# Running the dense parts of layers 2 and 3, one batch half at a time, inside the attention periods of the other half

## The edit

Layers 2 and 3 become one list of 16 items for one pipeline (`a1`): items 0 to 7 are layer 2, items 8 to 15 layer 3. Period p scores item p, takes maxima of item p+1 and prepares the context of item p+2. The dense work between the layers is cut into two halves of four batches, `e2a` (batches 0 to 3, after item 3) and `e2b` (after item 7); each is a "guest" (`Half`) whose steps are placed by hand-written tables in periods 4 to 6 and 8 to 10, next to the attention's steps. `e3a` and `e3b` are the ends of layer 3: some of `e3a` in periods 12 and 15, the rest and `e3b` in period 16, after the last attention. `Own`, `d_mid["L2"]` and layer 1 stay at full width.

```diff
-        class Heads:
+        class Attention:
+GUESTS = {'e2a': {...
+         ('pe', 4): 'proj:M0.2 e.mean:K0 e.var:M0.4 e.rep:K1 u0:S6 u1:S8 y:PV4 o.mean:PV5 o.var:V2',
+         ('pe', 5): 'o.rep:OT qk:T2 val:K0 max0:PV3 max1:PV3 max2:PV3 max3:PV3 turn:M2.4 sc00:V1 sc01:V1 sc10:PV5 '
+                    'sc11:PV5 at0:PV5 sc20:PV5 sc21:PV5 at1:PV5 sc30:PV5 sc31:PV5 at2:PV5 at3:MTa',
+         ('pe', 6): 'own:M0.0 m.mean:S2 m.var:PV1 m.rep:PV2 q:S7',
+         ('dve', 4): 'e.x:M0.2 e.xc:M0.2 e.sq:M0.2 e.vs:M0.4 e.xh:M0.6 e.scaled:M0.6 e.shifted:M1.0 in0:M1.6 in1:M2.1 '
+                     'h0:M2.3 h1:M2.4 gated:M2.7 x:maxall o.xc:part1 o.sq:part1',
+         ('pool', 5): 'o.rs:hat2 q.r:hat2 q.1:hat2 b00:hat2 q.2:hat2 b10:hat2 b20:hat2 clear2:k2.2',
+         ('sp', 5): 'q0:load q1:load q2:load k0:load k1:load k2:load shift:s2.1',
+         ('sp', 6): 'm0:s2.1 m1:s2.1 m2:s2.1'},
...
+ 'e2b': {...
+         ('pe', 10): 'sc00:OT sc01:OT sc10:OT sc11:OT at0:OT sc20:OT sc21:OT at1:OT sc30:OT sc31:OT at2:OT at3:OT '
+                     'own:S1 m.mean:M0.2 m.var:K2 m.rep:M0.5 q:M0.7',
...
+        halves = [Half(tag, h, longs, ending, l, follow, GUESTS.get(tag, {}))
+                  for tag, h, ending, l, follow in (("e2a", 0, "3", "L2", "L3"), ("e2b", 1, "7", "L2", "L3"),
+                                                    ("e3a", 0, "11", "L3", None), ("e3b", 1, "15", "L3", None))]
```

`name:step` in a table means: this guest step comes right behind that step of the attention. The ring banks of all products are written out in a table (`BANKS`). The core of a half:

```diff
+            def own_sum(self, pe, n):
...
+                for i, left in enumerate((own_values[n], own_ones)):
+                    at = (2 * i + n % 2) * LQ
+                    for a in range(OWN_ROWS):
+                        for t in range(4):
+                            last = pe.matmul(ps[t * GW:(t + 1) * GW, at:at + LQ], left[:, t if i == 0 else 0, a, :],
+                                             probs[:, a, t, :], start=(a == 0), stop=(a == OWN_ROWS - 1),
+                                             skip_group_check=True)
...
+            def scalar(self, act):
+                        yield self.done("act", act.activation(self.lift[:, j, :], self.ps(f"u{i}")[:, j % 2 * HT:(j % 2 + 1) * HT],
+                                                              ACT.Identity, bias=vec(nm["b1"], j)), f"u{j}")
...
+            def pool_queries(self, pool, t, s):
+                yield self.done("pool", pool.tensor_tensor(x, x, parts[:, 0, :], ALU.subtract), f"{t}.r")
+                yield self.done("pool", pool.tensor_copy(parts[:, 1, :], x), f"{t}.1")
```

```diff
-                        sp.dma_start(qstack[slot_rows(slot), 0:PAIRS * B * QB]
...
+                        for h in range(2):
+                            sp.dma_start(half_queries(rows.start, rows.stop, h, rows.step),
```

More of the change, by code:

```diff
@@ L128, in after @@
         return self.names.index(name) + 1
[L131 to L168, removed]
@@ L171, in wait_steps, with wait_all @@
[L171 to L191, removed]
+def wait_all(eng, *needs):
+    most = {}
+    for ticks, value in needs:
+        most[ticks] = max(most.get(ticks, 0), value)
+    for ticks, value in most.items():
+        eng.wait_ge(ticks.sem, value)
@@ L462, in ring_read, with guest, at, after @@
+            def guest(self, n):
+                tag, step = n[1:].split(".", 1)
+                return self.guests[tag], step
+            def at(self, eng, i, name):
+                return self.ticks[eng], self.ticks[eng].after(f"{i}.{name}")
+            def after(self, eng, i, name):
+                ticks, value = self.at(eng, i, name)
+                return ticks.sem, value
+            def free(self, key):
+                last = self.before[key]
                 if last is None:
                     return []
-                return [self.at(*self.reader[last[0]], last[1] - lead)]
@@ new lines, in free, with loads, context_T, run @@
+                i, n = last.split(".", 1)
+                eng, name = self.taker[n]
+                return [self.at(eng, int(i), name)]
+            def loads(self, i):
+                return sum(k % 2 == i % 2 and self.items[k][0].hat == self.items[i][0].hat for k in range(i + 1))
+            def context_T(self, i):
+                u = i % 2
+                return ctxT_sb[:, :] if self.items[i][0].hat else nat_sb[:, u, :, :].rearrange("p c k -> p (c k)")[:, 0:S]
+            def run(self, eng, engine, p, only=None, beside=None):
+                step = {"pe": self.pe_step, "act": self.act_step, "dve": self.dve_step, "pool": self.pool_step,
+                        "sp": self.sp_step}[eng]
+                for n in self.order[eng, p]:
+                    if n[0] == "@":
+                        g, name = self.guest(n)
+                        g.advance(eng, name)
+                    elif only is None or only(n):
+                        i = p + self.lead(n)
+                        ins = step(engine, n, i, i % 2, i // 2, *self.items[i])
+                        if eng != "sp":
+                            self.ticks[eng].done(ins, f"{i}.{n}")
+                        if beside:
+                            beside(n, p)
@@ L1684, in _ @@
+            keep_busy(pe, 2)
+            pe.wait_ge(d.dve.sem, d.dve.after("ln.xh"))
+            d.product(pe, "q", [(w(NAMES["L2"]["q"]), xh_t)])
+            keep_busy(pe, 2)
+            pe.wait_ge(d.dve.sem, d.dve.after("q"))
+            pe.wait_ge(loaded_w3, 16)
+            a1.run("pe", pe, -1, only=lambda name: name[0] in "VM")
+            for p in a1.periods():
+                a1.run("pe", pe, p)
         @block.scalar
         def _(act):
+            for g in halves:
+                g.begin("act", act)
@@ L1822, in _ @@
                 statistics(n)
-            a0.later("dve", dve, beside=later_statistics)
+            for p in a0.periods(-1):
+                a0.run("dve", dve, p, beside=later_statistics)
             d = d1
@@ L1916 @@
+            for p in a1.periods(-1):
+                a1.run("dve", dve, p)
 def kernel(**inputs):
```

1466 lines of the change are left out of this document (904 added, 562 removed), and 33 rows, old and new, of tables (EARLY_L3, GUESTS, WEIGHTS).

## The computation

```
q, k, v  = split(modulate(ln(x)) @ W_qkv + b_qkv)          # own attention, 16 heads of 8 features
x        = x + gate_a * (softmax(q k^T / sqrt(8)) v @ W_proj + b_proj)
q_c      = ln(x) @ W_qc + b_qc                             # cross-attention to 1500 context rows
k_c, v_c = split(ln(context) @ W_kvc + b_kvc)              # layer 3: context without ln
x        = x + softmax(q_c k_c^T / sqrt(8)) v_c @ W_cproj + b_cproj
x        = x + gate_m * (gelu(modulate(ln(x)) @ W1 + b1) @ W2 + b2)
```

## The kernel as it stood

| | |
|---|---|
| three runs, us | 942.44, 942.62, 946.31; median 942.62 |
| span of the profiled execution, first to last instruction | 938.1 us |
| what the median has beyond that span | 4.5 us |
| busy of the span | PE 830.9 (89%), DVE 608.9 (65%), ACT 493.2 (53%), POOL 380.5 (41%) |
| mean granted TensorE clock | 0.956 of 2.4 GHz |

### Profiler output for the unedited kernel

How to read it: one execution, slowest core, us unless ns; L and a number is a source line. 1 busy time by engine, 2 the same in 40 slices (tenths; PEclk the granted TensorE clock), 3 DMA queues, 4 the chain that set the end, 5 groups by cost and what they waited for, 6 DMA issues and landing times.

```text
span 938.1 us, 22783 instructions
## 1 busy us (share of the span) xinstructions
PE 830.9 (89%) x9500; PEld 535.1 (57%) x9500; DVE 608.9 (65%) x1282; ACT 493.2 (53%) x741; POOL 380.5 (41%) x490
## 2 busy tenths in 40 slices
PE   6669999998899886768999999888786899999986
PEld 4346677775656343534777776544452466666653
DVE  7967787777132763747777777535375677777825
ACT  8357677775422203334777776521431566776541
POOL 7666666640005017354666662011314333333000
PEclk9799999999999998987999999999887799999999
DMA  7994445349443004355444433010517244443100
GB/s 201 240 215 133 133 128 137 101 118 326 163 135 80 17 13 143 88 130 127 133 131 121 133 95 88 2 67 7 138 47 187 73 137 138 138 138 101 45 2 10
DMA packets 76838, 106.89 MB, mean 114 GB/s; under 512 B 9370, under 2 KB 70426, under 8 KB 76480
## 3 DMA queue, kind: packets, MB, share of 16 engines
q1 hardware_dynamic: 76160, 104.81, 40.8%
q10 hardware_dynamic: 576, 0.63, 0.3%
HBM read 41.56 MB, written 0.23 MB: 45 GB/s over the span
## 4 chain that ended last, share of the span: by engine, by line
PE 60%; DVE 20%; issue 9%; POOL 5%; ACT 4%; DMA 1%; SPq 1%; DVEq 0%; POOLq 0%; ACTq 0%
PE ring_ps L531 12%; PE oacc_ps L557 11%; PE score_ps L545 10%; PE ring_ps L515 6%; PE ring_ps L508 6%; DVE max_sb L660 5%; PE ring_ps L1190 3%; DVE tok L959 3%; PE ring_ps L500 2%; ACT prob_sb L634 2%; PE oacc_ps L324 1%; PE ring_ps L521 1%; PE score_ps L1037 1%; DVE bn_tmp L1775 1%; POOL kstack L1529 1%
## 5 line engine op out<-in xcount | busy, mean ns | idle before, releaser
L660 DVE TENSOR_REDUCE max_sb<-ring_ps 128x1 f32<-128x500 f32 x576 | 365.5, 673 | 127.2 <-PE ring_ps L531 125.2
L634 ACT ACTIVATE prob_sb<-score_ps 125x896 f32<-125x896 f32 x288 | 255.3, 919 | 89.7 <-PE score_ps L545 89.5
L531 PE MATMUL ring_ps<-kstack,qstack 128*128 128x500 bf16 x576 | 205.3, 399 | 24.9 <-DVE max_sb L660 8.7
L545 PEld LDWEIGHTS score_ps<-qstack,kstack 128*128 128x128 bf16 (+1 forms) x2304 | 136.9, 102 | 48.4 <-ACT prob_sb L634 11.8
L545 PE MATMUL score_ps<-qstack,kstack 128*128 128x112 bf16 (+1 forms) x2304 | 157.8, 215 | 7.1 <-ACT prob_sb L634 5.4
L738 POOL TENSOR_TENSOR key_sb<-key_sb,part_sb 128x500 f32<-128x500 f32 x72 | 81.9, 1137 | 198.7 <-ACT key_sb L616 198.1
L557 PE MATMUL oacc_ps<-prob_sb,val_sb 125*32 125x168 f32 (+1 forms) x3456 | 139.5, 294 | 1.5 <-ACT prob_sb L634 1.4
L557 PEld LDWEIGHTS oacc_ps<-prob_sb,val_sb 125*32 125x32 f32 x3456 | 97.5, 109 | 48.5 <-issue 20.2
L531 PEld LDWEIGHTS ring_ps<-kstack,qstack 128*128 128x128 bf16 x576 | 51.0, 98 | 99.0 <-issue 50.1
L1234 POOL TENSOR_TENSOR tok_rstd<-tok_var,minus_half 112x4 f32<-112x4 f32 x8 | 8.2, 1021 | 196.2 <-DVE tok_var L1248 196.1
L744 POOL TENSOR_TENSOR part_sb<-key_sb,part_sb 128x500 bf16<-128x500 f32 x72 | 81.9, 1137 | 5.8
(11 more groups left out here) (226 smaller groups left out, 979.5 us busy)
## 6 DMA issues: line engine op xcount, KB each, us to landing
kstack<-part_sb SPq DMA_DIRECT2D x432, 125.0 KB, 2.4
nat_sb<-ctx_nat SPq DMA_DIRECT2D x20, 672.0 KB
qstack<-qpart_sb SPq DMA_DIRECT2D x30, 224.0 KB, 3.6
nat_sb<-ctx_T SPq DMA_DIRECT2D x8, 750.0 KB, 4.9
w_sb<-ctx_nat SPq DMA_DIRECT2D x5, 672.0 KB
w_sb<-weights SPq DMA_DIRECT2D x1, 3268.5 KB, 14.3
kstack<-ctx_T SPq DMA_DIRECT2D x4, 750.0 KB, 10.5
nat_sb<-ctx_nat SPq DMA_DIRECT2D x20, 78.0 KB
```

What stands on the lines that cost most here:

```text
L531: last = pe.matmul(ps[:, 0:KB], queries(p, n, D), kstack[:, u, p, j * KB:(j + 1) * KB], start=True, stop=True)
L545: last = pe.matmul(score_ps[0:window(c), c % 2, p // 4, at:at + 2 * LQ], kstack[:, u, p, c * CK:c * CK + window(c)], queries(p, n), start= ...
L634: ins = act.activation(dst, score_ps[0:CK, c % 2, :, 0:HALF], ACT.Exp)
L660: ins = dve.tensor_reduce(max_sb[:, p, j:j + 1], ring_ps[:, self.bank[name], 0:KB], AX.X, ALU.max)
```

## Measured

New time over old: 0.9391, so faster.

The changed kernel took 885.94 us (median of 881.34, 883.98, 887.91 and 888.77), the kernel before 942.53 beside it: ratio 0.9391, 95% interval 0.935 to 0.9431. Forecast were 882 us, 860 to 910, faster with 0.91. Timed twice more, beside the experiments, it gave 883.11 and 884.44 us, ratios 0.937 (0.9337 to 0.9403) and 0.9381 (0.9359 to 0.9403).

What follows compares the result with a forecast made beforehand. PE's work bounds the steady periods, chains of hops the 132.8 us between attentions. -112.1 + 41.2 + 4.3 - 3 + 9 = -60.6 takes the span from 938.1 to 877.5; plus 4.5, 882 us, range 860 to 910.

Steps and rivals of the forecast that it cites:

- Periods, -112.1 us: Layers 2 and 3: 16 pipelined periods, costed from old rows without guests, take 363.1 us instead of 475.2.
- a guest-free period longer than its old row: Sign of a wrong prediction: steady periods without a guest should stay at 24.1 and 22.9 us.
- Guests on PE, +41.2: Dense halves' products on PE inside the periods: 19.9 us a half, plus 1.4 in periods 12 and 15; bounds 36 to 48.
- The small products: Value and softmax-sum products of layer 3's own attention: about 1.0 us a batch; upper bound if 32 cost 2 us.
- Biases and splits at nothing: Guest periods: moved biases and splits on DVE, ACT and POOL cost nothing, covered by the periods' stretch by PE.
- Waits in the periods, +9: PE waits in guest periods: 1.5 us at each of three DMA waits a half; bounds 0 to 26.
- The rival of DVE blocked by POOL: Guest hops lose 6 us a half to the port shared with POOL: +12, 894 us; chance 0.10.
- Doubled query DMAs, +4.3: SP queue: six more DMAs; +3.3 before layer 2's cross-attention, +0.5 each at layer 0 and layer 2's own attention; bounds 1, 8.
- The tail, -3: From the last `O` to the end: about 27 us instead of 30.0; bounds -6 and +3.
- Beyond the span: The median's time beyond the traced span: 4.5 us, added to 877.5 to give 882.
- The hops: Rival: PE waits whole hops of 1.8 us at 44 places, 79 instead of 9: 952 us; chance of slower 0.06.

Runs made afterwards that it cites:

- experiment 3: Changed kernel with the softmax sums of layer 3's own attention left out: 878.12 us.
- experiment 5: Against the changed kernel: query splits back on DVE, 887.12 us; own-key splits on POOL, 885.46. Key splits spread on DVE, in a kernel with later query DMAs: 877.96.
- experiment 7: The changed kernel unaltered, timed again beside other variants, with traces compared for what moves between runs: 883.11 and 884.44 us.
- experiment 4: Changed kernel with the dense half's steps up to its MLP's last product in one place behind S8 in periods 4 and 8: 911.13 us, ratio 0.9639.

## Afterwards

### Why the prediction was right, step by step

- **Periods, -112.1 us.** Right in kind. Without guests, and without the list of banks, the 16 periods sum to 364.8 instead of the 363.1 forecast from old rows: period 0 took 1.4 more (granted clock 0.89, 0.95 in the row), the eight of layer 3 took 0.19 more each, period 14 took 1.1 less. In the changed kernel the bank order adds 0.3 to each of periods 1 to 3. The prediction had named a guest-free period longer than its old row as a sign of being wrong; it came, at 0.2 to 0.6 us a period. Why layer 3's are 0.19 longer was not tried.
- **Guests on PE, +41.2.** Measured 42.2. By halves 20.4 and 20.0 for a forecast 19.9, periods 12 and 15 the rest. The small products, the term that set the upper bound, were right (experiment 3).
- **Biases and splits at nothing.** Right for the time: every guest period stayed bound by PE but for the waits below. DVE worked up to 25.4 us and ACT up to 24.2 in periods of 31 to 37. The biases were not tried apart.
- **Waits in the periods, +9.** Measured 8.2, of which 7.4 in the guest periods: right in size by luck, since the mechanism was another than the text gave. It charged three DMA waits a half; PE waited for no DMA in a guest period. It waited for DVE behind the keys' splits (2.4 us in period 9), for the own maxima, and for ACT's exponentials. The rival of DVE blocked by POOL was thus real at one of its places, where it can be a fifth of its price at most (2.4 of 12 us), since experiment 5 doesn't separate the lock from DVE's own work. The 9 us charged to DMA waits were not paid; waits for DVE and ACT, charged at nothing, came to nearly as much.
- **Doubled query DMAs, +4.3.** Near as a sum by luck, wrong in its parts. Layer 2's cross-attention lost 2.2 us (23.44 to 25.63 from the first query DMA to period 0; forecast 3.3). Layer 0 lost 4.0 ahead of its second shift step (3.2 to 4.8 in nine traces), where 0.5 was forecast: the step looked at item 0's first `M` alone, while the queue carries its lateness on to the keys of item 1. Part of the 4.0 is again the clock (0.90 in that stretch, 1.00 before). Layer 0's periods then gave 1.6 back, as the last one fell from 22.89 to 20.27; this was in no term, and its cause was not tried beyond that `OTT` is not it (before, PE waited 2.0 us for `max_sb` there, after not at all). Without these 1.6 the DMAs cost 6.2 us for a forecast 4.3, inside the bounds of 1 and 8. Layer 2's own attention showed no loss apart from the clock's scatter.
- **The other 4.7 us** of the late start of period 0 stand in the stretch of experiment 7, at a lower granted clock. They are not the change's: the third trace, of the same code, has this stretch 0.5 us under the kernel before.
- **The tail, -3.** Measured -4.8 (25.2 for 30.0).
- **Beyond the span**, +4.5. Every recorded run that gives both has 1.8 to 2.0 us between its time and its span. So most of the other 2.7 was no time outside the span: the trace of the kernel before was of an execution faster than the median one. The changed kernel's median lies 3.8 above its trace's span, made up in the same way (1.8 outside, 2.0 because the traced execution was a fast one), so the term was nearly right.
- **The hops.** The lump of experiment 4 measured what the tables hide: 16.3 us of waits and 8.6 us by the clock in two of six guest periods. Its five exposed hops cost 1.5 to 1.8 us each on average, near what the prediction's rival had (1.8). Its mechanism is real; the tables keep it off.

### What to carry to other kernels

Serial work of one half put among the steady work of the other costs on the busiest engine little more than its own length (here 42 us of products and 8 of waits, against 110 us that the periods fall by without guests), provided that steps of the steady work stand between every producer and its reader. A queue that issues at 0.63 us a DMA is part of every start: give each reader only the DMAs that it needs, and follow the queue to the second item, not only to the first. Price a wait with the clock behind it, and compare traces at equal granted clock before giving a few us to an edit.

### What was unexpected of the hardware

- Behind some waits of PE the granted clock was lower, and stayed so while PE was busy again: 9.5 us of waits within a period of 44.6 went with 0.85, 4.3 us in period 5 stood ahead of a period 6 at 0.88, 2.0 us ahead of the same period at 1.00. It did not go by the length alone: 2.2 us in period 5 stood ahead of 0.90, 2.5 us ahead of 1.00, and period 9 kept 1.00 around a wait of 1.8 us.
- A run of 64 small fp32 product instructions, 1.0 to 1.1 us long, was broken by a wait of 0.3 to 2.4 us in nine of eleven traces, behind the 46th instruction in eight of them and behind the 48th in the ninth.
- A DVE cast of 224 columns took 0.28 us when it began between two POOL instructions, and 1.00 when it began beside one.
